# Self-attention projections in fp32r parts, with new orders in the fill and at the change-over

### What is the reference?

```python
def _attn(x, ctx, wq, wk, wv, wo, bo, heads):            # heads = 20, of width 8
    q, k, v = x @ wq, ctx @ wk, ctx @ wv                 # each split into heads
    a = softmax(einsum('bhid,bhjd->bhij', q, k) * dh ** -0.5)
    return einsum('bhij,bhjd->bhid', a, v) @ wo + bo

h1 = _ln(x, n1_g, n1_b)
x = _attn(h1, h1, q1, k1, v1, o1_w, o1_b, heads) + x     # self-attention: the change is here
h2 = _ln(x, n2_g, n2_b)
x = _attn(h2, context, q2, k2, v2, o2_w, o2_b, heads) + x
a, g = split(_ln(x, n3_g, n3_b) @ ff_w1 + ff_b1)
x = (a * gelu(g)) @ ff_w2 + ff_b2 + x
...                                                      # a second block: attention with 8 heads
```

### Which lines change?

The inputs `hT` of self-attention are kept as a high fp32r part and a low one (the rest), and the weights likewise; a product is then high x high, high x low and low x high. The 32 tail rows are stacked four times (high and low of both sides) so that one product of 128 rows covers them. Queries and keys of both images of a duo are one product of 256 columns each, the tails of query and key together another. The values are still projected image by image. ScalarE, VectorE and GpSimd make the parts. Buffers are shared with the feed-forward stage. The fill stands in another order, with 16 idle products where 11 stood (after the first eight); GpSimd's feed-forward weight splits move to later stages, and the first down-projection of the feed-forward (`down(0)`, with its residual) moves to just before the second group's up-projections.

```diff
-SPLIT_AFTER, NORM_AFTER = (10, 11, 15, 16, 20, 21, 25, 26), (33, 35, 36, 37)
+SPLIT_AFTER, NORM_AFTER = (20, 21, 23, 25, 26, 28, 30, 31), (33, 35, 36, 37)
...
+SELF_PIECES = [("wq", D0), ("wk", D0), ("wt", 4 * D1), ("wv", D), ("wo", D), ("wo_tail", D)]
 ATTENTION_PIECES = [("wq", D), ("wk", D), ("wv", D), ("wo", D), ("wo_tail", D)]
-SELF_TAIL_PIECES = [("wq", D), ("wk", D), ("wv", D)]
+SELF_TAIL_PIECES = SELF_PIECES[0:4]
...
-            pool.wait_ge(h_step, 2 * j + 1)
+            pool.wait_ge(h_step, h_steps(j) + 1)
             pool.tensor_tensor(h[:, j % 2, 0:D], xg[:, j % 2, :], M.LN[:, 2 * (j // B) + 1, :], ALU.add).then_inc(h_step, 1)
+            if j < B:
+                pool.wait_ge(h_step, h_steps(j) + 2)
+                tail = h[:, j % 2, D0:D].unsqueeze(1).broadcast_to([N, 2, D1])
+                pool.tensor_copy(hs[:, j % 2, 0::2, :], tail).then_inc(h_step, 1)
+                pool.wait_ge(h_step, h_steps(j) + 3)
+                high = hs[:, j % 2, 0:1, :].bitcast(F32).broadcast_to([N, 2, D1])
+                pool.tensor_tensor(hs[:, j % 2, 1::2, :], tail, high, ALU.subtract).then_inc(h_step, 1)
...
         normalise(1)
         pool.memset(all_ones[:, :].bitcast(F32), 1.0).then_inc(zeroed, 1)
+        pool.wait_ge(w_step, 2)
+        pool.wait_ge(h_step, h_steps(2))
+        pool.wait_ge(zeroed, 5)
+        raw = tails[0].sb[64:128, :]
+        pool.tensor_tensor(w_tail[64:128, :], raw, w_tail[64:128, :].bitcast(F32), ALU.subtract).then_inc(tail_split, 1)
+        pool.wait_ge(tail_split, 1)
         pool.wait_ge(M.marks.loaded, 16)
         rstd_at_start(pool, 1)
+        place_keys(0)
         normalise(2)
-        place_keys(0)
+        place_keys(1)
         place_queries(0)
-        place_keys(1)
         place_queries(1)
...
+            to = (hTr if j < B else hT)[:, j % 4, :, :]
...
+        def copy_both(d, e):
+
+            if e == 0:
+                act.wait_ge(qk_done, 3 * d + 2)
+                if d >= 2:
+                    act.wait_ge(s2_done, last_pair(3 * d - 5) + 1)
+                act.activation(qk[:, 2 * d % 4:2 * d % 4 + 2, :, :], QK[:, :].rearrange("p (k e n) -> p e k n", k=2, e=2),
+                               ACT.Copy).then_inc(qk_ready, 2)
+            elif e == 2:
+                act.wait_ge(qk_done, 3 * d + 3)
+                if d >= 2:
+                    act.wait_ge(s2_done, last_pair(3 * d - 4) + 1)
+                r = rows_of(SLOTS * d + TAIL)
+                for which in range(2):
+                    for e in range(2):
+                        q = 64 * which + 32 * e
+                        last = act.activation(qk_tail[r + 32 * e:r + 32 * e + 32, d % 2, which, :],
+                                              QK[q:q + 32, N * e:N * e + N], ACT.Copy)
+                last.then_inc(qk_ready, 1)
+
+        def split_weights():
+
+            act.wait_ge(weights[0].loaded, 16)
+            act.activation(w_high[:, :], weights[0].sb[:, 0:W_SELF], ACT.Copy).then_inc(w_step, 1)
+            act.wait_ge(tails[0].loaded, 16)
+            act.activation(w_tail[:, :], tails[0].sb[:, :], ACT.Copy).then_inc(w_step, 1)
...
         if first < 0:
             act.wait_ge(zeroed, 4)
+            split_weights()
             copy_hT(0)
             copy_hT(1)
             copy_qk(0)
-            copy_qk(1)
             copy_hT(2)
             copy_qk(2)
...
+        def low_part(j):
+            dve.wait_ge(hT_ready, j + 1)
+            dve.tensor_tensor(hT_low[:, j % 4, :], MISC[:, 0:N], hTr[:, j % 4, 0, :].bitcast(F32), ALU.subtract)\
+               .then_inc(low_ready, 1)
...
+    def first_parts(dve):
+
+        dve.wait_ge(w_step, 1)
+        dve.tensor_tensor(w_low[:, :], weights[0].sb[:, 0:W_SELF], w_high[:, :].bitcast(F32), ALU.subtract).then_inc(w_ready, 1)
+        for j in range(2):
+            dve.wait_ge(hT_ready, j + 1)
+            dve.tensor_tensor(hT_low[:, j, :], MISC[:, 0:N], hTr[:, j, 0, :].bitcast(F32), ALU.subtract).then_inc(low_ready, 1)
...
+        def split_product(out, parts, moving):
+
+            high, low, tail = parts
+            for k, (w, t) in enumerate(((high, moving(0)), (high, moving(2)), (low, moving(0)), (tail, moving(1)))):
+                last = pe.matmul(out, w, t, start=(k == 0), stop=(k == 3))
+            return last
+
+        def project_both(d, e):
+
+            u = 2 * d % 4
+
+            def moving(part):
+                return hT_low[:, u:u + 2, :] if part == 2 else hTr[:, u:u + 2, part, :]
+
+            if e == 0:
+                if d == 0:
+                    pe.wait_ge(w_ready, 1)
+                    pe.wait_ge(tail_split, 1)
+                pe.wait_ge(hT_ready, 2 * d + 2)
+                pe.wait_ge(low_ready, 2 * d + 2)
+                if d >= 1:
+                    pe.wait_ge(qk_ready, 3 * d)
+                    pe.wait_ge(v_ready, 2 * (d - 1))
+                for which in range(2):
+                    cols = slice(D0 * which, D0 * which + D0)
+                    out = QK[:, 256 * which:256 * which + 256].rearrange("p (e n) -> p e n", e=2)
+                    last = split_product(out, [w[:, cols] for w in (w_high, w_low, w_tail)], moving)
+                last.then_inc(qk_done, 2)
+            elif e == 2:
+                pe.wait_ge(qk_ready, 3 * d + 2)
+                pe.wait_ge(v_ready, 2 * d)
+                four = [w[:, 2 * D0:3 * D0] for w in (w_high, w_low, w_tail)]
+                split_product(QK[:, 0:256].rearrange("p (e n) -> p e n", e=2), four, moving).then_inc(qk_done, 1)
...
                 last = pe.matmul(QK[0:nk, 0:D], M.ctxT[:, j % B, :], weights[1].piece("wv", C), start=True, stop=True)
             else:
-                pe.matmul(QK[:, 0:D], hT[:, j % 4, 0, :], weights[0].piece("wv"), start=True, stop=False)
-                last = pe.matmul(QK[:, 0:D], hT[:, j % 4, 1, :], tails[0].piece("wv"), start=False, stop=True)
+                out, u, cols = QK[:, 0:D], j % 4, slice(3 * D0, W_SELF)
+                pe.matmul(out, hTr[:, u, 0, :], w_high[:, cols], start=True, stop=False)
+                pe.matmul(out, hT_low[:, u, :], w_high[:, cols], start=False, stop=False)
+                pe.matmul(out, hTr[:, u, 0, :], w_low[:, cols], start=False, stop=False)
+                last = pe.matmul(out, hTr[:, u, 1, :], w_tail[:, cols], start=False, stop=True)
...
+        def first_scores():
+
+            pe.wait_ge(kB_ready, 1)
+            for a in range(2):
+                for n in range(2):
+                    (own, blocks, _), r = operands(n), rows_of(n) + 32 * a
+                    done = pe.matmul(rows_down(n)[:, 512 * a:512 * a + 512].rearrange("p (m n) -> p m n", m=4),
+                                     own[r:r + 32, 0, :], blocks[r:r + 32, :, :], start=True, stop=True,
+                                     tile_position=(r, 0))
+                    if a == 1:
+                        done.then_inc(s1_done, 1)
...
             turn(0)
             keep_busy(pe, 3)
             turn(1)
+            keep_busy(pe, 2)
             project(0)
+            keep_busy(pe, 4)
+            first_scores()
+            turn(2)
+            project(2)
             keep_busy(pe, 1)
-            project(1)
-            keep_busy(pe, 1)
-            scores(0, -1)
-            turn(2)
-            scores(1, -1)
-            project(2)
             turn_max(0)
             scores(2, -1)
-            keep_busy(pe, 2)
+            keep_busy(pe, 3)
             turn_max(1)
-            keep_busy(pe, 4, True)
+            keep_busy(pe, 3, True)
...
     def down(pe, j):
         k, q = j // Q, j % Q
         pe.wait_ge(f_ready, FT * (k + 1))
-        if j == 0:
-
-            pe.wait_ge(fold.vT_ready, 2)
+        if j < 2:
+
+            pe.wait_ge(low_ready, 2 * Q - 1 + j)
         if j >= 2:
...
-            if k >= 1 and t >= FT - Q:
+            if k >= 1 and t >= FT - Q and Q * (k - 1) + t > FT - Q:
                 down(pe, Q * (k - 1) + t - (FT - Q))
...
-                if i == 8:
+                if i == 22:
                     last.zero(pool, 0)
-                elif i == 6:
+                elif i == 18:
                     fold.repeat_ca(pool)
                 elif i in SPLIT_AFTER:
...
             start.statistics(dve, 0)
             start.vector(dve, 0)
             start.statistics(dve, 1)
+            attn.first_parts(dve)
+            start.vector(dve, 1)
             attn.pad_values(dve, 0)
-            start.vector(dve, 1)
             attn.pad_values(dve, 1)
             start.statistics(dve, 2)
             attn.vector_ahead(dve)
...
+            ffn.residual(dve, 0)
...
+            ffn.down(pe, 0)
             ffn.tensor(pe, 1, 0, OUTPUTS_AT)
             fold.tensor_outputs(pe)
             ffn.tensor(pe, 1, OUTPUTS_AT, FOLD_AT)
```

More of the change, by code:

```diff
@@ L92, in __init__ @@
         self.table = sb("table", [N, 1])
+        self.turned, self.turned_tail, self.turned_low = (sb(name, [128, 1024], F32R) for name in ("hT4", "hsT4", "hT_low4"))
         self.stats = sb("stats", [N, B, 6])
```

(49 more changed lines are left out.)

20 lines of the change are left out of this document (10 added, 10 removed).

### Where does the old version spend its time?

One profiled execution on the slowest core, in us unless ns is written; L12 is line 12 of the kernel. 1 busy time (PEld: TensorE's weight loads), 2 busy tenths in 40 slices (PEclk: granted clock), 3 DMA queues, 4 the chain that ended last, 5 costly groups with the idle time before them and its releaser, 6 DMA issues. The chain is left out here.

```text
span 276.7 us, 7765 instructions; the slowest of 8 cores (274.4 to 276.7 us)
## 1 busy us (share of the span) xinstructions
PE 259.7 (94%) x2978; PEld 187.1 (68%) x2978; DVE 165.4 (60%) x392; ACT 124.1 (45%) x280; POOL 127.2 (46%) x242
## 2 busy tenths in 40 slices
PE   5799999999999899899999989999999999999986
PEld 5555566665666566455556857699887877877764
DVE  4787576787868868696853542133355546546643
ACT  2215554546646555554566332323134544444452
POOL 5775667697795968866784490010010011011000
PEclk9999999999999999999999998999999999999999
DMA  6707700000000000000000000100000000000000
GB/s 113 223 1 217 255 0 2 11 0 2 2 0 4 0 6 0 4 2 0 2 1 2 0 0 2 24 0 4 0 2 2 2 15 13 2 17 12 14 15 25
DMA packets 3828, 6.90 MB, mean 25 GB/s; under 512 B 544, under 2 KB 3040, under 8 KB 3536
## 3 DMA queue, kind: packets, MB, share of 16 engines
q1 hardware_dynamic: 3792, 6.41, 8.3%
HBM read 5.59 MB, written 0.66 MB: 23 GB/s over the span
## 5 line engine op out<-in xcount | busy, mean ns | idle before, releaser
L496 ACT ACTIVATE pT_a<-scores 128x1024 f32<-128x1024 f32 (+1 forms) x40 | 41.0, 1025 | 47.2 <-PE scores L762 47.2
L559 DVE TENSOR_REDUCE negmax_a<-scores 128x8 f32<-128x1024 f32 (+1 forms) x40 | 47.5, 1188 | 16.8 <-PE scores L749 16.2
L381 POOL TENSOR_TENSOR blocks_a<-qk_a,marks_sb 128x512 f32<-128x512 f32 (+1 forms) x32 | 32.5, 1026 | 19.8 <-ACT qk_a L468 16.5
L749 PE MATMUL scores<-blocks_a,qk_a 32*128 32x512 f32 (+1 forms) x128 | 35.4, 624 | 3.1 <-ACT pT_a L496 2.0
L756 PE MATMUL scores<-blocks_a,qk_a 32*128 32x512 f32 (+1 forms) x128 | 36.2, 638 | 0.2 <-ACT pT_a L496 0.2
L1309 POOL COPY xpad_l<-X 128x160 f32<-128x160 f32 x8 | 2.5, 317 | 65.9 <-PE bank L1657 60.3
L762 PE MATMUL scores<-maxB_a,all_ones_a 32*128 32x512 f32 (+1 forms) x80 | 32.2, 791 | 0.0
L567 DVE TENSOR_TENSOR maxB_a<-bank,marks_sb 64x512 fp32r<-64x512 f32 x40 | 27.4, 685 | 6.8 <-PE bank L772 6.2
L787 PEld LDWEIGHTS bank<-pT_a,vpad_a 128*32 128x32 f32 (+1 forms) x640 | 16.0, 109 | 13.4 <-issue 13.0
L1426 DVE TENSOR_REDUCE negmax_l<-scores 96x8 f32<-96x1024 f32 (+1 forms) x16 | 18.7, 1168 | 8.8 <-PE scores L1585 8.7
L787 PE MATMUL bank<-pT_a,vpad_a 128*32 128x128 f32 (+1 forms) x640 | 22.5, 276 | 0.2 <-ACT u_a L504 0.2
(11 more groups left out here) (229 smaller groups left out, 704.8 us busy)
## 6 DMA issues: line engine op xcount, KB each, us to landing
ff_pack_sb<-in_ff_pack SPq DMA_DIRECT2D x1, 1685.0 KB, 11.4
last_pack_sb<-in_last_pack SPq DMA_DIRECT2D x1, 1040.0 KB, 13.4
VEC<-in_vectors SPq DMA_DIRECT2D x1, 640.0 KB, 7.9
out<-yt_l SPq DMA_DIRECT2D x8, 80.0 KB, 1.6
self_pack_sb<-in_self_pack SPq DMA_DIRECT2D x1, 400.0 KB, 6.2
cross_pack_sb<-in_cross_pack SPq DMA_DIRECT2D x1, 400.0 KB, 5.4
ctxT<-in_ctxT SPq DMA_DIRECT2D x1, 360.0 KB, 3.8
X<-in_x SPq DMA_DIRECT2D x2, 160.0 KB, 4.3
```

The source lines that it names most:

```text
L381: pool.tensor_tensor(to[:, :, 0:nk], source.unsqueeze(1).broadcast_to(shape), mask.unsqueeze(2).broadcast_to(shape), ALU.mult).then_inc(re ...
L496: act.activation(pT[0:nk, n % AHEAD, :], S2[0:nk, :], ACT.Exp, scale=scale).then_inc(p_ready, 1)
L559: dve.tensor_reduce(to, src, AX.X, ALU.max, negate=True).then_inc(max_ready, 1)
L749: first = pe.matmul(rows_down(n1)[:, 512 * a:512 * a + 512].rearrange("p (m n) -> p m n", m=4)[:, :, 0:nk], own[r:r + 32, 0, :], blocks[r: ...
```

### How long did it take before?

| | before |
|---|---|
| time, median of 3 runs (lowest, highest) | 279.98 us (278.06, 316.35) |
| the profiled execution: its own time | 278.49 us |
| its span, slowest core (core 7) | 276.7 us |
| spans of cores 0, 1, 2, 4, 6, clock 1.000 | 274.4 to 275.0 us |
| spans of cores 3, 5, 7, clock 0.994 | 276.3 to 276.7 us |
| busy of the span: TensorE, VectorE, ScalarE, GpSimd | 94%, 60%, 45%, 46% |
| 44 to 64 us (self stages): TensorE, VectorE, ScalarE, GpSimd | 19.44, 15.06, 10.42, 16.78 of 20 us |
| 104 to 124 us (cross stages): the same | 18.59, 15.91, 10.70, 16.58 of 20 us |

### What did the forecast say?

TensorE was taken to set the pace through the attention stages. The terms -3.6 +4.4 +1.5 -1.1 -1 gave about 0, and with some weight on fast values -2 us: forecast 278 us, range 273 to 282.

### What happened to the run time?

Run time went up by 2.4%.

The changed kernel takes 285.69 us (median; 284.64 to 285.89, 4 runs), the kernel before in the same comparison 279.02 us. The ratio is 1.0245, 95% interval 1.0184 to 1.0307: slower, by about 6.7 us; whether by more than 2% the interval leaves open. The ratio is taken over the fast runs alone, without the one of 316.35 us of the kernel before. The forecast was 278 us.

What follows compares the result with a forecast made beforehand.

Steps and rivals of the forecast that it cites:

- The fill: Before the attention stages: weight split, low parts and two more GpSimd operations per image come ahead of GpSimd's placements; adds 1 us.
- Values: Value projections: four narrow fp32r products at the fp32 rate, held likelier than not; eight images lose 4.4 us.
- slower rival: Narrow fp32r at the fp32 rate and GpSimd falling behind in the cross stages: 284 us; slower by over 2%, 0.08.
- Queries and keys: Their projections in self-attention: twelve fp32r products of 256 columns take 1.4 us; a duo gains 0.9 us, four duos 3.6.
- That this saving comes off the end: Attention stages: TensorE is busy almost without a break, so what its queue saves shortens the kernel; no separate size.
- unless a helper falls behind: Attention stages: the exception under which TensorE's saving does not come off the end; no size given.
- Work moved into the cross stages: Cross stages: four weight splits move there, where GpSimd has little room; adds 0.5 us.
- The change-over: Where TensorE stands 1.06 us for a feed-forward low part: the first down-projection fills the gap, minus 1.1 us.
- a dip of the clock: At the change-over: cores with a clock of 0.994 may lose their dip, up to 1.8 us; counted as 1.

### Why was the prediction wrong?

The kernel became slower by 2.45% where about 0.7% faster was forecast. **The main cause is the fill**, the stretch before stage 0 (each of the 40 score stages is marked by the start of its exponential on ScalarE). Stage 0 starts at 26.6 us on average over the cores, for 20.7 before, and 7.5 us later on the slowest core (21.02 to 28.49). Of these 5.9 us, 4.0 are a longer chain of parts that must be made before the first projection and the first maxima, and 1.9 are TensorE's clock, which fell in the waits of that chain: with 14 more idle products in the waits and nothing else changed, stage 0 came at 24.6 us on average and the clock stayed at 1.00. Up to stage 5 the delay is 5.4 us on core 0 and 7.6 on core 1. The stages from there to the end of self-attention give back 0.9 and 0.7 us, the cross stages lose 2.3 and 3.5 us more, and the rest gives back 1.2 and 1.4 us.

Point by point:

- **The fill, forecast at +1 us: this step failed, by its size.** The forecast named the weight split, the low parts and GpSimd's new operations, and put 1 us for them all without adding up the chain; it put nothing for the clock. The first projection now needs both images of the first duo (two images), both weight parts and all tails, and starts at 11.78 us for 8.63 (core 0). VectorE works in order, so a reduction whose scores were ready stood behind image 2's low part: with VectorE's clear of padded values (2.19 us) out of the way it idled 3.41 us there, and with the reductions put ahead stage 0 came 0.9 us sooner. In a kernel with all the repairs named below, leaving out GpSimd's tail operations of the first four images, whose tail products then multiply zeros, brought stage 5 1.5 us sooner, and the kernel to 276.68 us.
- **Values, forecast as probably +4.4 us: wrong, and on the other side.** Products of 160 columns in fp32r start 0.11 us apart; four take 0.49 us, two fp32 products 0.54. The handover of 0.23 us after two 96-column products was no proof of a rate. This error worked against the other one: without the term the forecast's own sum would have been about -4.2 us, still further from the +6.7 measured. The time that it named for its slower rival, 284 us, is near the measured one, but that the rival's first condition, slow fp32r, is false makes this luck.
- **Queries and keys, forecast -3.6 us: right in kind.** A duo takes 1.02 us (eight products, core 1, from 44.10 to 45.12) and 0.58 (four), for 1.78 and 0.55 before: -0.7 us a duo, -2.9 us in all.
- **That this saving comes off the end: only half true.** The forecast named the condition, "unless a helper falls behind", and did not price it. In stages 5 to 20 only 0.9 us arrived (core 0, 49.80 to 48.93 us). With the low part put ahead of the reduction in VectorE's queue, one exchanged line, these stages took 47.5 us, so 2.3 us arrived. TensorE's two waits for it, at 38 and 55 us, had been 1.02 and 1.15 us.
- **Work moved into the cross stages, forecast +0.5 us: missed.** It was 2.3 us on core 0 and 3.5 on core 1. The forecast counted the weight splits and passed over the second block's clears, moved from stage 8 to 22 in the same diff. With the clears alone put back, the cross stages took 1.5 us less on cores that had kept a full clock there and up to 2.7 us less on the others, and the kernel 283.71 us.
- **The change-over, forecast -1.1 us and up to -1.8 for a dip of the clock: right.** From stage 38 to the end cores gained 1.2 to 1.3 us, and 2.9 us where the clock had dipped.

With the terms of core 0 as measured: +5.4 - 0.9 + 2.3 - 1.2 = +5.6 us, its span 274.4 to 280.0. Five repairs together (clears back at stage 8, idle products in the gaps of the fill, VectorE's clear cut up and early, the first reductions ahead of image 2's low part, the later low parts ahead of the reduction) brought the kernel to 280.19 us, ratio 1.0051, and with image 3's low part moved too it took 280.36 us, ratio 1.0013. Cores at full clock then span 275.6 to 276.1 us, for 274.4 to 275.0 before. So the products' gain is real and does not quite pay for the rest of the longer fill. In stage 0 of that kernel TensorE still waits 1.6 us for a reduction behind a normalisation that waits for GpSimd. What stays open is how some 2.2 us of the delay, left without the tail operations, divide between ScalarE's weight copies, GpSimd's weight tails, the joint product and the larger load of tail weights (272 KB for 60, landing at 9.0 us for 8.5 on core 0).

### What carries over to other kernels?

A faster product that needs parts made by other engines lengthens the chain to the first product; price that chain engine by engine, from the landing of the inputs to the first stage, and not by the added busy time. In an in-order queue put a small operation where its input is ready, not where its consumer is: behind something that waits, 0.3 us of work made TensorE wait 1.0 to 1.8 us here. Read a moved call for everything it does, and ask of each new gap on TensorE what the clock does after it.

### What was not expected of the hardware?

- fp32r products of 160 and of 256 columns start at nearly the same distance, 0.11 and 0.12 us, where 512 columns start 0.23 us apart. So 160 columns are bound by something else than columns, perhaps the load of their weights; that was not tested. The Trainium skill, page "TensorE: Matmul & The Clock Gate", section "LDWEIGHTS (loading the stationary operand)", lets a load take its column count over 1.2 GHz; that is an estimate of 107 ns for 128 columns, and the traces agree with such a floor (0.11 to 0.12 us).
- The clock fell after gaps that are short each. On core 0 TensorE was busy 2.66 of 6 us (6 to 12 us), its longest wait there 1.58 us, and the next stretch had 0.72. A gap of 2.28 to 2.30 us at 102 to 105 us stood on all cores; the clock was 0.83 (100 to 110 us) on cores 1 to 5 and 7 and 1.00 on cores 0 and 6. The same program loses it on different cores from run to run.
- The granted clock in the profile can miss a low stretch: on core 6 it says 1.00 at 12 to 18 us, and products of 256 columns start 0.21 us apart there, 0.12 us at full clock.
- Gains in one place do not add up with the clock in another: the one gap in stage 22 cost 1.5 us with a full clock and up to 2.9 us without (stages 23 to 24, 5.96 us for 3.07), and how many cores lost the clock there differed from run to run.
